# Folding the feed-forward gate into W2 for the last three row blocks of the second half

## The edit

A second copy of W2's row blocks 11, 12 and 13 is loaded into buffers that are free by then. VectorE multiplies it by `ff_row` in steps 21 to 23, ScalarE rounds its high part over `w2_hi` and VectorE writes its low part over `w2_lo`, one step later. The second half's tiles sum steps 14 to 26 in the bank they had, and steps 27 to 29, with the gated blocks, in a second bank (2 or 3). In its step 27, behind `h_lo` of that step, VectorE takes the first of these sums, multiplies it by the gate and adds it to `y`, for tiles 2 and 3. At the end one addition, second bank plus `y`, makes each piece, all of them on VectorE. The modulation that gives `ff_row` begins at step 12, where it began at step 14.

```diff
+GATED_FROM = 11
+GATED = ALONE - GATED_FROM
+FIRST_GATED = FT + GATED_FROM
...
-ON_GPSIMD = range(TILES - 2, len(PIECES) - 1, 2)
...
-        FF_MOD_AT, GATES_AT = 14, 24
+        FF_MOD_AT, GATE_W2_AT, GATES_AT, UNGATED_AT = 12, 21, 24, 27
...
+            def load_w2_again(j):
+                sp.dma_start(to_gate[j], w2_in[:, GATED_FROM + j]).then_inc(w2_again[j], 16)
+
+            sp.wait_ge(u2_lo_done, HALVES * KD)
+            for j in range(GATED - 1):
+                load_w2_again(j)
...
+            load_w2_again(GATED - 1)
...
-            for n in ON_GPSIMD:
-                i, cols = PIECES[n]
-                pool.wait_ge(gated, n + 1)
-                add(x[:, i, cols], x[:, i, cols], y[:, i, cols]).then_inc(y_out[n], 1)
...
-                begins = step == (0 if i < HTILES else ALONE)
+                begins = step in ((0,) if i < HTILES else (ALONE, FIRST_GATED))
                 ends = step == (FT if i < HTILES else STEPS) - 1
-                last = product(tile_bank(i)[:], hi[:, tile(i)], lo[:, tile(i)], w2_hi[:, f],
-                               w2_lo[:, f], begins, ends)
+                closes = i >= HTILES and step == FIRST_GATED - 1
+                acc = gated_bank(i) if step >= FIRST_GATED else tile_bank(i)
+                last = product(acc[:], hi[:, tile(i)], lo[:, tile(i)], w2_hi[:, f],
+                               w2_lo[:, f], begins, ends or closes)
+                if closes and i < TILES - 1:
+                    last.then_inc(ungated_done, 1)
...
+                if step >= FIRST_GATED:
+                    pe.wait_ge(gated_split, step - FIRST_GATED + 1)
...
+                if GATE_W2_AT < step <= GATE_W2_AT + GATED:
+                    j = step - GATE_W2_AT - 1
+                    act.wait_ge(w2_gated, j + 1)
+                    copy(w2_hi[:, GATED_FROM + j], to_gate[j]).then_inc(gated_hi_done, 1)
...
+            def gate_w2(j):
+                dve.wait_ge(w2_again[j], 16)
+                mul(to_gate[j], to_gate[j], ff_row[:]).then_inc(w2_gated, 1)
+
+            def split_gated(j):
+                f = GATED_FROM + j
+                dve.wait_ge(gated_hi_done, j + 1)
+                low(w2_lo[:, f], to_gate[j], w2_hi[:, f]).then_inc(gated_split, 1)
+
+            def gate_ungated(i):
+
+                if i < TILES - 1:
+                    dve.wait_ge(ungated_done, 1)
+                else:
+                    dve.wait_ge(h_used, FIRST_GATED)
+                then(mul(x[:, i], tile_bank(i)[:], ff_row[:]))
+                side(add(y[:, i], y[:, i], x[:, i]))
...
+                if step == GATE_W2_AT:
+                    dve.wait_ge(ff_row_ready, 16)
+                if GATE_W2_AT <= step < GATE_W2_AT + GATED:
+                    gate_w2(step - GATE_W2_AT)
+                if GATE_W2_AT < step <= GATE_W2_AT + GATED:
+                    split_gated(step - GATE_W2_AT - 1)
+                if step == UNGATED_AT:
+                    for i in range(HTILES, TILES):
+                        gate_ungated(i)
...
+            settle()
             for n in range(HTILES, len(PIECES)):
-                gate(n)
-                if n not in ON_GPSIMD:
-                    add_residual(n)
+                i, cols = PIECES[n]
+                dve.wait_ge(acc_done, i + 1)
+                add(x[:, i, cols], gated_bank(i)[:, cols], y[:, i, cols]).then_inc(y_out[n], 1)
```

More of the change, by code:

```diff
@@ L231, in build @@
         y_biased, acc_done, gated = sem("y_biased"), sem("acc_done"), sem("gated")
+        ungated_done = sem("ungated_done")
+        w2_again = [sem(f"w2_again{j}") for j in range(GATED)]
+        w2_gated, gated_hi_done, gated_split = sem("w2_gated"), sem("gated_hi_done"), sem("gated_split")
         def tile(i):
@@ L306, in tile_bank, with gated_bank @@
             return bank[TILES + i]
+        def gated_bank(i):
+            return bank[i]
         Y_BANK = (6, 2)
@@ L339, in build @@
         STATES_SECOND_AT, C_SECOND_AT, NORM_SECOND_AT, TURN_SECOND_AT, INPUT_SECOND_AT = 0, 6, 6, 10, 11
-        FF_MOD_AT, GATES_AT = 14, 24
+        FF_MOD_AT, GATE_W2_AT, GATES_AT, UNGATED_AT = 12, 21, 24, 27
         ff_gate_w = [b_raw[:].rearrange("p k c s -> p (k c s)")[:, 0:D], b_raw[:].rearrange("p k c s -> p (k c s)")[:, D:2 * D],
                      c_gated[:, 0], c_gated[:, 1]]
+        u2_flat = u2[:].rearrange("p k t -> p (k t)")
+        to_gate = [u2_flat[:, 0:D], u2_flat[:, D:2 * D], ff_gate_w[0]]
         W1_AHEAD, W2_AHEAD, W1_BEFORE_INPUT = GROUP, 1, 2
```

## The program it belongs to

```python
mod = t @ Wm + bm
shift_a, scale_a, gate_a, shift_ff, scale_ff, gate_ff = jnp.split(mod, 6, axis=-1)
y_mod = _ln(y) * (1 + scale_a[:, None]) + shift_a[:, None]
a_y = _s5(y_mod, Lam_re, Lam_im, B_re, B_im, C_re, C_im, D_diag, log_step)
y = y + gate_a[:, None] * a_y
...
y_mod = y_norm * (1 + scale_ff[:, None]) + shift_ff[:, None]
h = jax.nn.gelu(y_mod @ W1 + b1)
ff_y = h @ W2 + b2
return y + gate_ff[:, None] * ff_y
```

## The kernel as it stood

| what | value |
|---|---|
| time, median of 3 | 149.88 us |
| the profiled execution's own time | 150.57 us |
| span in the profile, slowest core | 148.8 us |
| spans of all cores | 147.0 to 148.8 us |
| TensorE busy | 137.4 us (92%) |
| VectorE busy | 94.0 us (63%) |
| ScalarE busy | 70.9 us (48%) |
| GpSimd busy | 42.8 us (29%) |

### One profiled run, no edit

The page is one execution under the profiler, slowest core; times in us unless marked ns, Lnnn a source line. Parts: engine busy times, 40 slices in busy tenths (PEclk is TensorE's granted clock), DMA queues, the critical chain, the costliest instruction groups (busy, mean ns, idle before and its releaser), DMA issues.

```text
span 148.8 us, 2324 instructions; the slowest of 8 cores (147.0 to 148.8 us)
## 1 busy us (share of the span) xinstructions
PE 137.4 (92%) x824; PEld 111.0 (75%) x824; DVE 94.0 (63%) x265; ACT 70.9 (48%) x154; POOL 42.8 (29%) x74
## 2 busy tenths in 40 slices
PE   2997889999997999999999999999999999999980
PEld 2985424688325989883998998888899899899850
DVE  1978988969998799999799478242231111451162
ACT  3296618788315887743375595432133232232300
POOL 2370683200303496453036430000000079000021
PEclk9999999999999999999999999999999999999999
DMA  7799999999999997894500000000001700021004
GB/s 124 222 273 280 349 366 356 325 302 308 365 339 322 346 322 188 228 282 127 119 22 0 4 0 0 0 0 4 0 0 4 62 10 0 0 82 62 0 0 141
DMA packets 6539, 22.07 MB, mean 148 GB/s; under 512 B 768, under 2 KB 2560, under 8 KB 4736
## 3 DMA queue, kind: packets, MB, share of 16 engines
q1 hardware_dynamic: 6384, 21.80, 48.7%
q10 hardware_dynamic: 144, 0.13, 0.3%
HBM read 20.87 MB, written 1.05 MB: 147 GB/s over the span
## 4 chain that ended last, share of the span: by engine, by line
PE 59%; DVE 14%; ACT 2%; issue 1%; ACTq 0%
PE bank L725 9%; PE bank L726 9%; PE bank L734 9%; PE bank L540 8%; PE bank L541 8%; PE bank L542 8%; DVE z L974 4%; PE bank L683 4%; DVE w_lo L974 3%; PE bank L610 2%; DVE z L1222 2%; DVE x L974 2%; DVE h_lo L974 1%; DVE par L974 1%; PE bank L690 1%
## 5 line engine op out<-in xcount | busy, mean ns | idle before, releaser
L974 DVE TENSOR_TENSOR h_lo<-bank,h_hi 128x256 fp32r<-128x256 f32 (+1 forms) x29 | 12.8, 440 | 40.8 <-ACT h_hi L804 40.8
L440 POOL TENSOR_TENSOR w_lo<-w_raw,w_hi 128x512 fp32r<-128x512 f32 x16 | 21.9, 1380 | 39.5 <-ACT w_hi L804 30.4
L725 PE MATMUL bank<-u_hi,w_hi 128*128 128x256 f32 (+1 forms) x120 | 31.8, 295 | 0.8 <-ACT u_hi L810 0.7
L726 PE MATMUL bank<-u_hi,w_lo 128*128 128x256 f32 (+1 forms) x120 | 31.1, 290 | 0.0
L804 ACT ACTIVATE h_hi<-bank 128x256 fp32r<-128x256 f32 (+1 forms) x29 | 11.6, 399 | 29.3 <-PE bank L542 29.2
L725 PEld LDWEIGHTS bank<-u_hi,w_hi 128*128 128x128 f32 x120 | 22.8, 190 | 3.0 <-issue 1.3
L540 PE MATMUL bank<-w_hi,h_hi 128*128 128x512 f32 x62 | 24.5, 394 | 0.0
L541 PE MATMUL bank<-w_lo,h_hi 128*128 128x512 f32 x62 | 24.4, 394 | 0.0
L542 PE MATMUL bank<-w_hi,h_lo 128*128 128x512 f32 x62 | 24.1, 389 | 0.0
L726 PEld LDWEIGHTS bank<-u_hi,w_lo 128*128 128x128 f32 x120 | 22.9, 191 | 1.4 <-issue 0.2
L938 ACT ACTIVATE bank<-bank,small 128x256 f32<-128x256 f32 (+1 forms) x30 | 13.9, 463 | 20.8 <-PE bank L734 20.8
(11 more groups left out here) (171 smaller groups left out, 185.0 us busy)
## 6 DMA issues: line engine op xcount, KB each, us to landing
mod_w<-h_mod SPq DMA_DIRECT2D x7, 1024.0 KB, 20.0
w_raw<-h_w SPq DMA_DIRECT2D x7, 1024.0 KB, 19.5
prefix<-h_prefix SPq DMA_DIRECT2D x4, 256.0 KB, 4.5
x<-h_x SPq DMA_DIRECT2D x4, 256.0 KB, 11.9
w_raw<-h_w SPq DMA_DIRECT2D x1, 768.0 KB, 20.9
b_raw<-h_b SPq DMA_DIRECT2D x1, 512.0 KB, 10.6
c_nat<-h_c SPq DMA_DIRECT2D x1, 512.0 KB, 17.5
b_raw<-h_mod SPq DMA_DIRECT2D x1, 512.0 KB, 12.7
```

The lines of the kernel that those rows point to most:

```text
L440: return nc.gpsimd.tensor_tensor(o, a, b, ALU.subtract)
L725: nc.tensor.matmul(hidden(step), w1_hi[g][:, k, part], u_hi[:, k, tokens(step)], start=(j == 0), stop=False)
L726: nc.tensor.matmul(hidden(step), w1_lo[g][:, k, part], u_hi[:, k, tokens(step)], start=False, stop=False)
L974: return nc.vector.tensor_tensor(o, a, b, op)
```

## On the chip

The kernel needs nearly the same time, 0.44% more.

The changed kernel takes 150.34 us (median of 13 runs, 149.94 to 151.79); the kernel before, beside it, 149.83 us. The ratio is 1.0044 with a 95% interval of 1.0027 to 1.0060, so the change costs 0.66 us (0.40 to 0.90). The forecast was 150.4 us.

What follows compares the result with a forecast made beforehand. The prediction took TensorE to bound the kernel to its last product, followed by a short VectorE tail and a store. A 1.25 us stall minus 0.75 us of tail gave +0.5 us: 149.88 becomes 150.4 us, range 149.7 to 150.9.

Steps and rivals of the forecast that it cites:

- TensorE bounds the kernel up to the last product: Whole kernel: TensorE sets the time until its last product ends at 144.40 us; a short VectorE tail and a store follow.
- The tail loses one addition, 0.75 us: Behind the last product: the addition after the two gate multiplications goes, so VectorE's tail shrinks by 0.75 us.
- Gating W2 is hidden: From step 18 on: VectorE idles about 2.4 us in each step, so gating W2 costs nothing; the product count is unchanged.
- The four operations take 2.65 us, and h_lo begins near 142.3: VectorE ahead of step 28's `h_lo`: two multiplications and two additions from 139.60 us delay its start from 140.80 us.
- TensorE stands still for 1.25 us and everything later moves by that: Step 28: TensorE wants `h_lo` at 141.49 us but it ends at 142.7, delaying every later product by 1.25 us.
- The sum: Whole kernel: +1.25 us of stall minus 0.75 us of tail gives +0.5 us, from 149.88 to about 150.4 us.
- The other ways: Outcomes besides the forecast: less or no stall, down to 149.1 us, or a clock fall, up to 153.3 us.
- VectorE's work overlaps more: VectorE ahead of step 28's `h_lo`: the four operations overlap more than forecast; no separate chance given.
- `h_lo` gets ahead: Step 28 on VectorE: `h_lo` passes the four operations, shortening TensorE's wait; no separate chance given.
- no stall at all: Step 28: TensorE does not wait, giving 149.1 us; faster by over 2% had a chance of 0.01.
- The clock didn't fall behind the stall: Behind the stall: a fall to 1.2 GHz would double the last 2.9 us of products, 153.3 us; over 2% slower: 0.02.

## Looking back

### Why the prediction was right

**The main cause.** The change costs 0.66 us (ratio 1.0044) because four operations of VectorE, which gate and add the first sums of tiles 2 and 3, stand in its queue ahead of the `h_lo` (the low part of the hidden units) that TensorE needs for the first product of step 28. They can't begin before tile 2's first sum is complete (139.59 us in the trace after), and `h_lo` begins only at 142.25. That product begins 1.28 us late, and TensorE's last product ends 1.39 us later than before. This loss is larger than the 0.82 us by which the tail, VectorE's work behind the last product, is shortened. Two runs show it. With only four such operations put into the kernel before, it took 1.0097 times as long (1.0071 to 1.0123), 1.46 us more. With the changed kernel left whole but for tile 3's pair of operations, moved behind the last `h_lo`, it took 0.9933 times as long as the kernel before (0.9916 to 0.9951), 1.0 us less.

**TensorE bounds the kernel up to the last product.** Right. Between 112 and 138 us TensorE is busy for all 26.00 us before and after, and its only wait in the trace after from 89 us to the end is the one of step 28.

**The tail loses one addition, 0.75 us.** Right. It went from 1.62 to 0.80 us, so 0.82 us. The 0.07 us on top of 0.75 come from VectorE being free when the last product ends: it begins 0.04 us behind it, where it began 0.13 us behind it while it was still at tile 2's last addition. That is 0.09 us less. The new pair takes 0.76 us, 0.02 us more than the two multiplications.

**Gating W2 is hidden.** Right. VectorE took 3.7 us more between 112 and 138 us with no wait of TensorE, and in the kernel with all of this work and tile 3's pair moved, TensorE's last product ended within 0.11 us of where it did before, counted from step 12. The earlier modulation, the second load of three row blocks and ScalarE's three more copies are in that kernel too. The reason given, that VectorE idles 2.4 us in each step from 18 on, holds for most steps, but ahead of the `h_lo` of steps 25 and 26 it had idled 1.36 and 0.78 us. With the new work the shortest such pause was 0.23 us.

**The four operations take 2.65 us, and h_lo begins near 142.3.** Right: 142.25 - 139.59 = 2.66 us. VectorE takes its instructions in the order in which they are written, and no later `h_lo` got ahead though ScalarE had its input ready at 140.72. The Trainium skill says the same in "PSUM — Partial Sum Buffer", section "Engine vs sequencer instructions": the queues of ScalarE, VectorE and GpSimd are strictly first in, first out. This trace agrees with it: `h_lo` waited from 140.72 to 142.25 us.

**TensorE stands still for 1.25 us and everything later moves by that.** The path was right, the size 0.14 us too small. The forecast's own times give less, an `h_lo` that ends at 142.7 and was wanted at 141.49, so 1.2 us. The product began 1.28 us late, 0.05 us of it between the end of `h_lo` (142.67) and the product's start. Another 0.11 us came behind it, of which the forecast had nothing: the first product after the stall took 0.50 us where such a product takes 0.40, and the next followed it after 0.33 us in place of 0.23.

**The sum.** Forecast +1.25 - 0.75 = +0.5 us. By the traces it was +1.39 - 0.82 = +0.57 us, and the runs gave 0.66 (0.40 to 0.90). What lies between 0.57 and 0.66 is within the interval. Both terms were a little too small, and since they have opposite signs the errors partly cancelled. That 150.4 lies so near the median of 150.34 us is in part luck: 1.0044 times the 149.88 us that the forecast started from is 150.54 us.

**The other ways.** That VectorE's work overlaps more, or that `h_lo` gets ahead, didn't happen. For no stall at all a time 0.75 us below the kernel before was named; with tile 3's pair moved, the kernel ended 0.74 us earlier by the traces and took 1.0 us (0.74 to 1.26) less by the ratio. The clock didn't fall behind the stall: the granted clock stayed in the highest tenth, its full 2.4 GHz level, and products of 512 columns behind it were again 0.23 us apart.

### What to carry to other kernels

Work moved out of the tail has to go somewhere in an engine's queue. Look at the instruction behind its new place, and at when the engine that bounds the kernel needs that instruction's result: here VectorE had from 139.59 to about 141.02 us (the product was due at 141.44 and needed an `h_lo` of 0.42 us), room for one pair of operations (1.33 us) and not for two (2.66 us). Half of the same work fitted ahead of the `h_lo` and the other half behind the last one, which turned a loss of 0.66 us into a gain of 1.0 us.

When cores differ by more than the effect, count ends from a late step that all of them share. From the `h_lo` of step 12 to the end of VectorE's last addition it was 56.22, 56.79, 55.48 and 57.68 us for the kernel before, the changed one, the one with tile 3's pair moved, and the kernel before with the four operations added. The differences, +0.57, -0.74 and +1.46 us, lie within the timed intervals, the second at its bound.

### What the runs showed that was not expected

A stall of TensorE costs more than the wait in its row. The trace after shows an idle time of 1.12 us, but the last product came 1.39 us later: 0.16 us are the overlap with the product ahead, which is lost, and 0.11 us come behind the wait. There the wait stands ahead of the weight load, and the load of the first product isn't hidden: load and product both start at 142.72, and the product that follows comes 0.10 us later than usual. Even where TensorE waited almost not at all (with tile 3's pair moved, `h_lo` ended at 140.56 and the product began at 140.65) the weight load began only at 140.60, the product took 0.46 us, and the next one came 0.07 us later than usual. That the late load is the reason is read from this order and was not tested apart. The Trainium skill ("PSUM — Partial Sum Buffer", section "Engine vs sequencer instructions") says that TensorE's queue lets a weight load overlap products in flight. The traces agree for products that don't wait: with tile 3's pair moved, the load of 140.71 runs while the product of 140.65 does. Behind the wait of 142.72 there was no such overlap for the first load.

The additions in the tail of the kernel before took 0.72 and 0.73 us for 128x256, about what 128x512 took elsewhere (0.69 us). Both of them ran while GpSimd was at an addition of the same form. A subtraction of that shape, also with both inputs in SBUF and with GpSimd idle, took 0.42 us, and four in a row, overlapping a little, 1.42 us in all. Each slow addition ended 0.28 us behind GpSimd's. Rows of the kernel before, GpSimd's timeline and VectorE's:

```profile
143.58 0.74 POOL L437 TENSOR_TENSOR x<-x,y 128x256 f32<-128x256 f32 x1 [17.47 <-DVE x L974]
145.02 0.72 POOL L437 TENSOR_TENSOR x<-x,y 128x256 f32<-128x256 f32 x1 [0.70 <-DVE x L974]
```

```profile
90.93 1.42 DVE L974 TENSOR_TENSOR u_lo<-u,u_hi 128x256 fp32r<-128x256 f32 x4
...
143.87 0.73 DVE L974 TENSOR_TENSOR x<-x,y 128x256 f32<-128x256 f32 x1
...
145.30 0.72 DVE L974 TENSOR_TENSOR x<-x,y 128x256 f32<-128x256 f32 x1
```

So some 0.3 us of the addition that the change removed may have been VectorE held up by GpSimd. Giving both of tile 3's additions to VectorE would have won back little of it: by these rows its four operations in a row would take about 1.42 us, an estimate, where the tail's three on VectorE and one on GpSimd took 146.02 - 144.53 = 1.49 us. That wasn't tried. The Trainium skill ("GPSIMD Engine Reference", section "1. Specifications") says that GpSimd's SBUF interfaces are shared with VectorE, with contention for VectorE instructions that have two SBUF inputs; these rows agree, but no run here isolates it.
